# Symmetric graph step with layer norm on eight cores: x centred ahead of the work, the residual added on VectorE behind the transposes, logits and squares in another order

## The chip, the cores and the metric

The kernel runs on all 8 cores of one Trainium2 chip, one batch element on each core, with no traffic between cores. The metric is device microseconds of the slowest core; less is better.

## The reference, cut to what matters

For each batch element, with 2048 nodes, 64 channels and U of 2048 x 16:

```python
Ws  = 0.5 * (W + W.T)                 # W = adj, 2048 x 2048
K   = Ws * sigmoid(U @ U.T)
deg = maximum(K.sum(-1), 1e-12);  d = rsqrt(deg)
K   = K * d[:, None] * d[None, :]
y   = x + w_scale * (K @ x)           # x: 2048 x 64
out = (y - mean(y)) / sqrt(var(y) + 1e-5)   # over the 64 channels
```

K is symmetric, so the kernel loads and multiplies only the blocks on and above the diagonal and gets the others by transposing.

## The kernel before, in words

The 2048 nodes are 16 row tiles of 128. Row tile t needs the 128-column blocks t to 15 of `adj` and of its transpose; both lie side by side in one load, 128 KB for a block. Each row is cut (table `CUTS`) into one to three **chunks** of up to 8 blocks, numbered through the whole kernel: 136 blocks, 32 chunks. Chunks 0 to 2 are row 0, chunks 3 and 4 row 1, and so on to chunks 19 and 20, which are row 9. SyncE loads them in this order into a ring `S` of 7 slots (L286 to L307); chunk c waits until the product of chunk c - 7 is done.

Four engines work on them side by side:

- **VectorE** (L422 on) adds the two halves of a chunk (`add`, L447), then multiplies the sum with the sigmoid tile in `K` and sums the row (`multiply`, L459). From chunk `AHEAD_FROM` = 20 on it adds chunk c + 1 ahead of multiplying chunk c. When a row and all its mirrored strips are there it makes the degree (L469, L471), at a place that the table `DEGREE_LAG` sets.
- **GpSimd** makes r = degree to the power -1/2 (L333) and Z = r * x * w_scale (L335) for each row.
- **TensorE** works through the hand-written list `ORDER`: `u` transposes a quarter of U, `l` makes logits of one 128 x 512 tile (L566), `s` transposes one **strip** of up to four blocks to the mirrored place (L572), `p9` adds the products of row tile 9 to Y for both halves of the nodes (parts 0 and 1), `p11.0` those of one part (L580), `x` adds the residual x / r of two row tiles to Y by multiplying with the identity (L594), `k0` and `k1` turn a part of Y back to nodes by rows (L605), with a matrix `centre` that takes the mean over channels away.
- **ScalarE** empties the PSUM ring `BANKS` of 6 banks in the same order: sigmoid of logits (L364), copies of strips with their sums (L367); it makes x / r for the first 12 rows (L373). Behind them come the sqrt table load (L385) and the end: `take_out` (L393) copies a part of Y to SBUF, `squares` (L397, L400), `root` (L405), `normalise` (L411). VectorE sums the squares (L510) and normalises the other six tiles of a part (L527).

All engines work in order. What a strip of `ORDER` waits for is the product of the chunk that holds its blocks; what `p9` waits for is Z of row 9; what a degree waits for is that ScalarE has emptied the strips of that row. ScalarE's end in the kernel before is

```python
            take_out(0)
            take_out(1)
            squares(0)
            root(0)
            normalise(0)
            squares(1)
```

Of the kernel before, what the change touches and what calls it, by code (L numbers as in the profile page):

```python
# [23 lines left out]
u0 l1 u1 u2 l1 u3 l4 s1 l2 s1 l12 p0 l3 p1 l2 x1  # L24
l1 s1 l2 s1 l1 s4 l1 s4 p2 s1 l1 s1 l4 s2 p3 l2
x1 s1 p4 p5 x1 l1 s1 l1 s4 l1 s5 p6 p7 x1 p8 s2
p9 s5 p10 p11.0 p11.1 s3 p12.1 x1 p12.0 x1 p13.1 p13.0 x1 p14.0 p15.0 p14.1
x1 k0 p15.1 k1
# [34 lines left out]
def adjacency_resnorm_kernel(nc, x, both, U, w_scale, out):  # L63
# [95 lines left out]
    with ctx:  # L159
# [58 lines left out]
        def act_turned(i):  # L218
            return bank(NF + 2 * i)[:, 0:C * ACT_TILES[i]].rearrange("p (t c) -> p t c", c=C)

        def dve_turned(i):
            n = PARTS[i][1] - PARTS[i][0] - ACT_TILES[i]
            return bank(NF + 2 * i + 1)[:, 0:C * n].rearrange("p (t c) -> p t c", c=C)
# [426 lines left out]
```

## Time and profile before

| | |
|---|---|
| time, median of 3 runs (lowest, highest) | 86.73 us (86.58, 87.03) |
| time of the profiled execution | 87.45 us |
| its span, first to last instruction of the slowest core (core 3) | 85.3 us |
| spans of the other cores | 83.5 to 84.5 us |
| TensorE busy on core 3 | 64.4 us (76%) |
| VectorE | 57.8 us (68%) |
| ScalarE | 52.3 us (61%) |
| GpSimd | 27.9 us (33%) |
| DMA, share of 16 engines | 70.1%, 18.48 MB read |

The profile is of one execution; the profiled execution took 2.15 us more than its span. Times inside it are counted from the first instruction of the core. Busy shares are means over the whole span: the loads run at full rate for the first two thirds only, so the share says little of any one stage.

### The profile page before, as it was taken

The page shows a single profiled execution, that of the slowest core. Times are in us where ns is not written, and L with a number is a line of the kernel's source. Part 1 is how long each engine was busy: PE and PEld are TensorE (multiplying, and loading weights), DVE is VectorE, ACT ScalarE, POOL GpSimd, SP SyncE. Part 2 cuts the span into 40 slices and gives each one's busy share as a digit, 9 for nine tenths or more (in the row PEclk, how much of TensorE's full clock was granted, in tenths as well). Part 3 has the DMA queues.
Part 4 walks back from the last instruction along what each step waited for, and adds up shares of the span by engine and source line. Part 5 has one row for each costly group of instructions (what it writes and reads, how often), then busy time and mean ns, then how long its engine had stood idle before and what let it go on. Part 6 is the DMA issues. An engine that isn't in the chain of part 4 may idle for free.

```text
span 85.3 us, 1264 instructions; the slowest of 8 cores (83.5 to 85.3 us)
## 1 busy us (share of the span) xinstructions
PE 64.4 (76%) x352; PEld 36.1 (42%) x352; DVE 57.8 (68%) x147; ACT 52.3 (61%) x159; POOL 27.9 (33%) x47
## 2 busy tenths in 40 slices
PE   0058945101999999999996999999999999996200
PEld 0037722002863269828341399443383344363100
DVE  4780569959879987749997899979999313001660
ACT  6353999500898889999990279940469191116640
POOL 6600080007280091522609018255468332000000
PEclk9999997555589999999999999999999999999975
DMA  1888999999999999999999999997570000000033
GB/s 25 158 198 271 279 348 348 305 327 351 303 343 360 343 326 309 338 326 349 319 277 331 351 347 308 309 301 192 164 164 22 0 8 4 0 0 0 0 123 123
DMA packets 5334, 19.08 MB, mean 224 GB/s; under 512 B 720, under 2 KB 1360, under 8 KB 5072
## 3 DMA queue, kind: packets, MB, share of 16 engines
q1 hardware_dynamic: 5328, 19.01, 70.1%
q8 instruction: 3, 0.05, 0.3%
q14 instruction: 3, 0.02, 0.1%
HBM read 18.48 MB, written 0.52 MB: 223 GB/s over the span
## 4 chain that ended last, share of the span: by engine, by line
DMA 36%; PE 36%; DVE 13%; SPq 4%; issue 3%; ACT 3%; POOL 2%; DVEq 0%
DMA S<-both 36%; PE Y L580 23%; PE BANKS L572 9%; DVE S L447 5%; DVE K L459 3%; SPq L293 2%; PE Y L594 2%; DVE sq_sum L510 1%; POOL r L333 1%; PE BANKS L605 1%; POOL Z L335 1%; ACT S L397 1%; ACT S L393 1%; SPq L301 1%; PE BANKS L566 1%
## 5 line engine op out<-in xcount | busy, mean ns | idle before, releaser
L580 PE MATMUL Y<-K,Z 128*64 128x512 f32 x128 | 30.6, 601 | 0.8 <-POOL Z L335 0.8
L447 DVE TENSOR_TENSOR S<-S 128x512 f32<-128x512 f32 (+7 forms) x32 | 23.3, 727 | 7.0 <-DMA S<-both 6.9
L459 DVE CUSTOM_DVE_ANT_0 K<-K,S 128x512 f32<-128x512 f32 (+7 forms) x32 | 24.7, 773 | 3.5 <-ACT K L364 1.8
L367 ACT ACTIVATE K<-BANKS 128x512 f32<-128x512 f32 (+3 forms) x37 | 19.1, 555 | 12.7 <-PE BANKS L572 12.7
L333 POOL TENSOR_TENSOR r<-deg_c,minus_half 128x1 f32<-128x1 f32 (+1 forms) x15 | 14.0, 930 | 33.6 <-DVE deg_c L471 33.6
L572 PE MATMUL BANKS<-ident,K 128*128 128x128 f32 x120 | 16.9, 282 | 6.6 <-DVE deg_parts L459 5.6
L364 ACT ACTIVATE K<-BANKS 128x512 f32<-128x512 f32 (+3 forms) x40 | 18.9, 558 | 4.1 <-PE BANKS L566 4.1
L572 PEld LDWEIGHTS BANKS<-ident,K 128*128 128x128 f32 x120 | 13.4, 142 | 12.2 <-issue 8.9
L566 PE MATMUL BANKS<-right,left 128*128 128x512 f32 (+3 forms) x40 | 14.9, 470 | 2.1 <-ACT right L360 1.1
L580 PEld LDWEIGHTS Y<-K,Z 128*64 128x64 f32 x128 | 8.1, 136 | 13.2 <-issue 10.1
L566 PEld LDWEIGHTS BANKS<-right,left 128*128 128x128 f32 x40 | 8.3, 230 | 6.6 <-ACT K L364 3.0
L367 ACT ACTIVATION_READ_ACCUMULATOR K<-BANKS 128x1 f32 x37 | 8.9, 244 | 0.0
L335 POOL TENSOR_TENSOR Z<-XW,r 128x64 f32<-128x64 f32 (+1 forms) x15 | 7.9, 524 | 1.2
L553 PE MATMUL BANKS<-ident,K 128*128 128x128 f32 x16 | 4.0, 416 | 4.8 <-DVE K L438 4.8
L510 DVE TENSOR_REDUCE sq_sum<-S 128x6 f32<-128x384 f32 x2 | 1.1, 552 | 7.7 <-ACT S L397 7.7
L553 PEld LDWEIGHTS BANKS<-ident,K 128*128 128x128 f32 x16 | 3.2, 220 | 5.1 <-issue 5.1
L373 ACT ACTIVATE XR<-X,r_inverse 128x64 f32<-128x64 f32 x12 | 3.7, 392 | 2.2 <-POOL r_inverse L342 2.2
L393 ACT ACTIVATE S<-Y 128x512 f32<-128x512 f32 x2 | 1.2, 598 | 6.3 <-PE Y L580 6.3
L325 POOL TENSOR_TENSOR XW<-X,ws 128x1024 f32<-128x1024 f32 x1 | 1.9, 1893 | 7.3 <-DMA X<-x 7.3
L469 DVE TENSOR_REDUCE deg<-deg_parts 128x1 f32<-128x9 f32 (+1 forms) x15 | 2.3, 156 | 2.6 <-ACT K L367 2.5
L594 PEld LDWEIGHTS Y<-ident,XR 128*64 128x64 f32 x32 | 2.1, 136 | 4.2 <-issue 3.8
L594 PE MATMUL Y<-ident,XR 128*64 128x128 f32 x32 | 3.2, 279 | 0.0
(41 smaller groups left out, 34.3 us busy)
## 6 DMA issues: line engine op xcount, KB each, us to landing
S<-both SPq DMA_DIRECT2D x5, 768.0 KB, 16.6
S<-both SPq DMA_DIRECT2D x5, 640.0 KB, 14.7
S<-both SPq DMA_DIRECT2D x6, 512.0 KB, 10.9
S<-both SPq DMA_DIRECT2D x3, 896.0 KB, 14.6
S<-both SPq DMA_DIRECT2D x2, 1024.0 KB, 16.0
S<-both SPq DMA_DIRECT2D x5, 256.0 KB, 6.2
S<-both SPq DMA_DIRECT2D x2, 384.0 KB, 9.4
X<-x SPq DMA_DIRECT2D x1, 512.0 KB, 8.6
```

What stands on the lines that cost most here:

```text
L333: pool.tensor_tensor(r[:, own], deg_c[:, own], minus_half.broadcast_to([P, t1 - t0]), ALU.pow).then_inc(r_made, 1)
L335: pool.tensor_tensor(Z[:, own, :], XW[:, own, :], by_node(r, t0, t1), ALU.mult).then_inc(z_made, t1 - t0)
L364: act.activation(K[:, t, blocks(j0, j1)], bank(i)[:, blocks(0, j1 - j0)], ACT.Sigmoid).then_inc(bank_emptied, 1)
L367: act.activation(K[:, j, blocks(a, b)], bank(i)[:, blocks(0, b - a)], ACT.Copy, accum_out=deg_parts[:, j, MOST_PIECES + g:MOST_PIECES + g ...
L373: act.activation(XR[:, t, :], X[:, t, :], ACT.Copy, scale=r_inverse[:, t:t + 1]).then_inc(act_divided, 1)
L447: dve.tensor_tensor(S[:, c % NS, 0:w], S[:, c % NS, 0:w], S[:, c % NS, w:2 * w], ALU.add).then_inc(dve_added, 1)
L459: dve.tensor_tensor_reduce(out=own, in0=own, in1=S[:, c % NS, 0:P * (j1 - j0)], scale=1.0, scalar=0.0, op0=ALU.mult, op1=ALU.add, accum_ou ...
L553: last = pe.transpose(bank(i)[:, blocks(n, n + 1)], M[:, QB * q + n, :], ident[:, :])
L566: pe.matmul(bank(i)[:, blocks(0, j1 - j0)], left[:, blocks(t, t + 1)], right[:, blocks(j0, j1)], start=True, stop=True).then_inc(bank_fill ...
L572: last = pe.transpose(bank(i)[:, blocks(n, n + 1)], K[:, t, blocks(j, j + 1)], ident[:, :])
L580: last = pe.matmul(Y[C * h:C * (h + 1), k, 0:n1 - n0, :], Z[:, t, :], columns[:, h, n0:n1, :], start=(t == 0), stop=(t == T - 1))
L594: pe.matmul(Y[C * h:C * (h + 1), k, at, :], XR[:, 2 * n + h, :], ident[:, :], start=False, stop=False)
```

## The change

Four things change together.

1. x is loaded in two pieces of 8 row tiles. VectorE sums each over the channels behind the products of chunks 0 and 1, GpSimd makes the mean and takes it away (ahead of its work for rows 0 and 1), and the pass that made x * w_scale is gone; w_scale is now a scale in `take_out`.
2. TensorE adds no residual and needs no `centre`: `turn` is four plain transposes to one bank. VectorE adds the turned bank and x / r to a tile `H` in SBUF (`add_residual`), and all that follows reads `H`.
3. `ORDER` puts 33 of the 40 logits tiles ahead of `p0` (20 before), and the strips and products stand in another order. `CUTS` makes 28 chunks of the 136 blocks: row 10 is one chunk (chunk 21, six blocks, 768 KB), rows 12 to 15 one each. `AHEAD_FROM` = 99 means that no chunk is added ahead.
4. ScalarE squares part 0 ahead of the copy of part 1.

```diff
-CUTS = ((7, 12), (9,), (10,), (10,), (10,), (11,), (11,), (12,), (12,), (13,), (12,), (14,), (14,), (14,), (15,), ())
+CUTS = ((7, 9), (8,), (10,), (10,), (11,), (11,), (11,), (11,), (12,), (13,), (), (14,), (), (), (), ())
-X_AFTER = 0
+X_PIECES = ((0, 8), (8, 16))
+X_AFTER = (0, 0)
+X_SUMS_AFTER = (0, 1)
+X_CENTRED_AFTER = (0, 1)
-DEGREE_LAG = (1, 0, 1, 1, 0, 1, 3, 1, 1, 0, 2, 2, 1, 1, 3, 0)
-AHEAD_FROM = 20
+DEGREE_LAG = (0, 2, 1, 1, 1, 1, 1, 3, 1, 0, 1, 1, 1, 2, 1, 1)
+AHEAD_FROM = 99
...
+        H = S[:, 3, 0:T * C].rearrange("p (t c) -> p t c", c=C)
...
-            pool.tensor_tensor(XW[:, :, :].rearrange("p t c -> p (t c)"), X[:, :, :].rearrange("p t c -> p (t c)"),
-                               ws.broadcast_to([P, T * C]), ALU.mult).then_inc(xw_made, 1)
...
+            def centre_piece(n):
...
+                pool.wait_ge(x_summed, n + 1)
+                pool.tensor_scalar(x_mean[:, own], x_sum[:, own], 1.0 / C, None, ALU.mult).then_inc(x_scaled, 1)
+                pool.wait_ge(x_scaled, n + 1)
+                pool.tensor_tensor(X[:, own, :], X[:, own, :], by_node(x_mean, t0, t1), ALU.subtract).then_inc(x_centred, 1)
...
-                act.activation(YT[:, t0 // 2:t1 // 2, :], Y[:, i, 0:(t1 - t0) // 2, :], ACT.Copy).then_inc(yt_copied, 1)
+                act.activation(YT[:, t0 // 2:t1 // 2, :], Y[:, i, 0:(t1 - t0) // 2, :], ACT.Copy, scale=ws[:, 0:1]).then_inc(yt_copied, 1)
...
-                act.wait_ge(y_turned, i + 1)
-                act.activation(SQ[:, rest_of(i), :], dve_turned(i), ACT.Square).then_inc(squared, 1)
+                act.wait_ge(added, i + 1)
+                act.activation(SQ[:, rest_of(i), :], H[:, rest_of(i), :], ACT.Square).then_inc(squared, 1)
...
             take_out(0)
+            squares(0)
             take_out(1)
-            squares(0)
             root(0)
...
+                for n in range(len(X_PIECES)):
+                    if c == X_SUMS_AFTER[n]:
+                        own = slice(*X_PIECES[n])
+                        dve.wait_ge(x_loaded[n], 16)
+                        dve.tensor_reduce(x_sum[:, own], X[:, own, :], AX.X, ALU.add).then_inc(x_summed, 1)
...
+            def add_residual(i):
+                own = slice(*PARTS[i])
+                dve.wait_ge(y_turned, i + 1)
+                dve.tensor_tensor(H[:, own, :], turned(i), XR[:, own, :], ALU.add).then_inc(added, 1)
...
+            add_residual(0)
             squares(0)
             variances(0)
             scales(0)
             normalise(0)
+            add_residual(1)
             squares(1)
...
-            def residual(n):
...
-                for h in range(2):
-                    pe.matmul(Y[C * h:C * (h + 1), k, at, :], XR[:, 2 * n + h, :], ident[:, :], start=False, stop=False)
...
-                    last = pe.matmul(to, YT[:, n, :], centre[:, :], start=True, stop=True)
+                    last = pe.transpose(bank(NF + i)[:, blocks(n - n0, n - n0 + 1)], YT[:, n, :], ident[:, :])
```

Where instructions now stand, at three places. The first is **TensorE around the first product `p0`** (L580 before, L593 after; L566 and L579 are logits, L572 and L585 strips). Before:

```order
L572 MATMUL BANKS<-ident,K 128x128 x2
L566 MATMUL BANKS<-right,left 128x256
L566 MATMUL BANKS<-right,left 128x512 x3
L566 MATMUL BANKS<-right,left 128x128
L566 MATMUL BANKS<-right,left 128x512 x6
L566 MATMUL BANKS<-right,left 128x384
L580 MATMUL Y<-K,Z 64x512 x4
```

After the change:

```order
L579 MATMUL BANKS<-right,left 128x512 x4
L579 MATMUL BANKS<-right,left 128x384
L579 MATMUL BANKS<-right,left 128x512
L579 MATMUL BANKS<-right,left 128x256
L585 MATMUL BANKS<-ident,K 128x128 x2
L593 MATMUL Y<-K,Z 64x512 x4
```

The strip of two blocks, which waits for row 1, now stands behind the logits and not ahead of twelve of them.

The second is **TensorE from the products of row 9 to the end**: `p8 p9 s5 p10 p11.0 s4`, then the last nine half products around `k0`.

```order
L593 MATMUL Y<-K,Z 64x512 x8
L585 MATMUL BANKS<-ident,K 128x128 x19
L593 MATMUL Y<-K,Z 64x512 x6
L585 MATMUL BANKS<-ident,K 128x128 x6
L593 MATMUL Y<-K,Z 64x512 x14
L603 MATMUL BANKS<-ident,S 128x128 x4
L593 MATMUL Y<-K,Z 64x512 x4
L603 MATMUL BANKS<-ident,S 128x128 x4
```

Before:

```order
L572 MATMUL BANKS<-ident,K 128x128 x5
L580 MATMUL Y<-K,Z 64x512 x2
L594 MATMUL Y<-ident,XR 64x128 x2
L580 MATMUL Y<-K,Z 64x512 x2
L594 MATMUL Y<-ident,XR 64x128 x2
L580 MATMUL Y<-K,Z 64x512 x4
L594 MATMUL Y<-ident,XR 64x128 x2
L580 MATMUL Y<-K,Z 64x512 x6
L594 MATMUL Y<-ident,XR 64x128 x2
L605 MATMUL BANKS<-centre,S 128x128 x4
L580 MATMUL Y<-K,Z 64x512 x2
L605 MATMUL BANKS<-centre,S 128x128 x4
```

Behind the last strips stood eight half products (two matmuls each), four residual pairs and a turn; now there are nine half products and a turn, and `k0` has two half products behind it instead of one.

The third is **VectorE at the end of row 9 and the start of row 10** (L447 and L446 add, L459 and L458 multiply, L469 and L468 make the degree). Before:

```order
L447 TENSOR_TENSOR S<-S 128x384
L447 TENSOR_TENSOR S<-S 128x256
L459 ISA K,deg_parts<-K,S 128x384
L459 ISA deg_parts 128x1
L469 TENSOR_REDUCE deg<-deg_parts 128x1
L471 TENSOR_SCALAR deg_c<-deg 128x1
```

After the change:

```order
L446 TENSOR_TENSOR S<-S 128x384
L458 ISA K,deg_parts<-K,S 128x384
L458 ISA deg_parts 128x1
L468 TENSOR_REDUCE deg<-deg_parts 128x1
L470 TENSOR_SCALAR deg_c<-deg 128x1
L446 TENSOR_TENSOR S<-S 128x768
```

The add of the next chunk, now three times as long, stands behind the degree of row 9 and no longer ahead of the product.

## Rows read from the trace of the kernel before

**Rows 1.** All cores: span and mean granted TensorE clock, the slowest core

```profile
core 3: 85.3 us, clock 0.921
```

**Rows 2.** Chain that ended last, core 3: start us, us, what

```profile
53.84 3.58 PE Y L580 x16
57.42 0.22 PE Y L594 x4
...
62.08 2.00 PE BANKS L572 x17
...
67.67 0.70 PE BANKS L572 x5
...
75.40 1.09 PE BANKS L605 x8
...
77.54 0.60 ACT S L393
```

**Rows 3.** Timeline of TensorE, core 3: start us, us, operation, [idle before <-releaser]

```profile
20.90 0.66 PE L572 MATMUL BANKS<-ident,K 128*128 128x128 f32 x2 [5.57 <-DVE deg_parts L459]
...
25.21 1.94 PE L580 MATMUL Y<-K,Z 128*64 128x512 f32 x8
```

**Rows 4.** Who waited for whom: engine line <- releaser: us in total, times, longest

```profile
DVE S L447 <- DMA S<-both: 6.9, 9, 2.0
```

**Rows 5.** Timeline of VectorE, core 3: chunks 0, 6, 13, 15 and 20

```profile
11.43 2.43 DVE L459 CUSTOM_DVE_ANT_0 K<-K,S 128x896 f32<-128x896 f32 x1 [1.81 <-ACT K L364]
...
26.37 0.96 DVE L447 TENSOR_TENSOR S<-S 128x768 f32<-128x768 f32 x1
27.48 0.96 DVE L459 CUSTOM_DVE_ANT_0 K<-K,S 128x768 f32<-128x768 f32 x1
...
44.68 0.82 DVE L459 CUSTOM_DVE_ANT_0 K<-K,S 128x640 f32<-128x640 f32 x1
...
48.01 0.82 DVE L447 TENSOR_TENSOR S<-S 128x640 f32<-128x640 f32 x1 [0.20 <-DMA S<-both]
...
56.50 1.11 DVE L447 TENSOR_TENSOR S<-S 128x384 f32<-128x384 f32 x2 [0.52 <-DMA S<-both]
57.53 0.55 DVE L459 CUSTOM_DVE_ANT_0 K<-K,S 128x384 f32<-128x384 f32 x1
```

**Rows 6.** Timeline of GpSimd, core 3: r and Z of row 9, Z of rows 14 and 15

```profile
58.55 0.97 POOL L333 TENSOR_TENSOR r<-deg_c,minus_half 128x1 f32<-128x1 f32 x1 [1.80 <-DVE deg_c L471]
59.60 0.48 POOL L335 TENSOR_TENSOR Z<-XW,r 128x64 f32<-128x64 f32 x1
...
70.57 0.40 POOL L335 TENSOR_TENSOR Z<-XW,r 128x128 f32<-128x128 f32 x1
```

**Rows 7.** Groups by line and shape: busy us, mean ns of one | idle before, releaser

```profile
L373 ACT ACTIVATE XR<-X,r_inverse 128x64 f32<-128x64 f32 x12 | 3.7, 392 | 2.2 <-POOL r_inverse L342 2.2
...
L527 DVE TENSOR_TENSOR S<-BANKS,rstd 128x384 f32<-128x384 f32 x2 | 1.1, 558 | 0.1
...
L411 ACT ACTIVATE S<-BANKS,rstd 128x64 f32<-128x64 f32 x4 | 1.0, 311 | 0.5 <-DVE rstd L522 0.5
```

**Rows 8.** Timeline of ScalarE, core 3: squares of part 0 and of part 1

```profile
78.03 0.48 ACT L397 ACTIVATE S<-BANKS 128x384 f32<-128x384 f32 x1
...
78.71 0.22 ACT L400 ACTIVATION_READ_ACCUMULATOR S<-BANKS 128x1 f32 x1
...
80.38 0.49 ACT L397 ACTIVATE S<-BANKS 128x384 f32<-128x384 f32 x1
```

**Rows 9.** DMA issues: operation, count, KB each, median us from issue to landing

```profile
S<-both SPq DMA_DIRECT2D x5, 768.0 KB, 16.6
```

**Rows 10.** Windows, core 3: us; PE, PEld, DVE, ACT, POOL busy; PEclk; DMA share; GB/s

```profile
10.00:14.00 4.00, 1.91 (x8) 1.07 (x7) 2.57 (x3) 3.93 (x9) 1.89 (x1) 0.98 0.98 326
...
22.00:24.00 2.00, 2.00 (x7) 1.61 (x6) 1.54 (x5) 2.00 (x7) 0.53 (x1) 0.50 0.93 304
24.00:26.00 2.00, 2.00 (x10) 1.11 (x10) 1.86 (x2) 2.00 (x5) 1.24 (x3) 0.97 0.99 354
```

More of the change, by code:

```diff
@@ L11 @@
 ROWS_PER_GROUP = (4, 4, 4, 2, 1, 1)
-CUTS = ((7, 12), (9,), (10,), (10,), (10,), (11,), (11,), (12,), (12,), (13,), (12,), (14,), (14,), (14,), (15,), ())
+CUTS = ((7, 9), (8,), (10,), (10,), (11,), (11,), (11,), (11,), (12,), (13,), (), (14,), (), (), (), ())
 MOST_BLOCKS = 8
-X_AFTER = 0
+X_PIECES = ((0, 8), (8, 16))
+X_AFTER = (0, 0)
+X_SUMS_AFTER = (0, 1)
+X_CENTRED_AFTER = (0, 1)
 ORDER = """
[L24 to L28, printed above, removed]
+u0 l1 u1 u2 u3 l12 s1 l20 s1 p0 l3 s1 p1 s4 l1 s2
+l1 s6 l1 p2 s1 p3 s1 p4 s1 p5 s2 p6 s7 p7 s1 l1
+p8 p9 s5 p10 p11.0 s4 p11.1 p12.0 p12.1 p13.0 p14.0 p15.0 p13.1 k0
+p14.1 p15.1 k1
 """
 BATCHES = (1,) * 14 + (2,)
-DEGREE_LAG = (1, 0, 1, 1, 0, 1, 3, 1, 1, 0, 2, 2, 1, 1, 3, 0)
-AHEAD_FROM = 20
+DEGREE_LAG = (0, 2, 1, 1, 1, 1, 1, 3, 1, 0, 1, 1, 1, 2, 1, 1)
+AHEAD_FROM = 99
 PART_ENDS = (8,)
@@ L114, in adjacency_resnorm_kernel @@
             PE_ORDER += [("products", (k, int(number))) for k in range(NPARTS)]
-    assert next(tiles_left, None) is None and next(strips_left, None) is None and next(pairs_left, None) is None
+    assert next(tiles_left, None) is None and next(strips_left, None) is None
     products_order = [what for kind, what in PE_ORDER if kind == "products"]
@@ L138, in fills_before_divide @@
     def fills_before_divide(n):
-        scaled_at = min(i for i, (kind, what) in enumerate(PE_ORDER) if kind == "products" and what[1] == 2 * n + 1)
-        return max(fills_until(scaled_at), fills_until(PE_ORDER.index(("residual", n))) - DIVIDE_AHEAD)
+        return fills_until(min(i for i, (kind, what) in enumerate(PE_ORDER) if kind == "products" and what[1] == 2 * n + 1))
     BATCH = [(sum(BATCHES[:b]), sum(BATCHES[:b + 1])) for b in range(len(BATCHES))]
@@ L216, in blocks, with turned @@
             return slice(P * j0, P * j1)
[L218 to L223, printed above, removed]
+        def turned(i):
+            n = PARTS[i][1] - PARTS[i][0]
+            return bank(NF + i)[:, 0:C * n].rearrange("p (t c) -> p t c", c=C)
         def rest_of(i):
@@ L242, in adjacency_resnorm_kernel @@
         ws_loaded = sem("ws_loaded")
-        x_loaded = sem("x_loaded")
+        x_loaded = [sem(f"x_loaded{n}") for n in range(len(X_PIECES))]
+        x_summed = sem("x_summed")
+        x_scaled = sem("x_scaled")
+        x_centred = sem("x_centred")
         ident_made = sem("ident_made")
@@ L268, in adjacency_resnorm_kernel @@
         y_turned = sem("y_turned")
-        centre_made = sem("centre_made")
+        added = sem("added")
         squared = sem("squared")
@@ L493, in _ @@
                 multiply(c)
+                for n in range(len(X_PIECES)):
+                    if c == X_SUMS_AFTER[n]:
+                        own = slice(*X_PIECES[n])
+                        dve.wait_ge(x_loaded[n], 16)
+                        dve.tensor_reduce(x_sum[:, own], X[:, own, :], AX.X, ALU.add).then_inc(x_summed, 1)
                 done = degrees_due(c + 2 if AHEAD_FROM <= c < NCH - 1 else c + 1, c + 1, done)
@@ L526, in normalise @@
                 dve.wait_ge(rstd_made, i + 1)
-                dve.tensor_tensor(OUT[:, own, :], dve_turned(i), by_node(rstd, own.start, own.stop), ALU.mult).then_inc(dve_normed, 1)
+                dve.tensor_tensor(OUT[:, own, :], H[:, own, :], by_node(rstd, own.start, own.stop), ALU.mult).then_inc(dve_normed, 1)
             divide_last()
             dve.wait_ge(eps_made, 1)
+            dve.wait_ge(act_divided, ACT_ROWS)
+            dve.wait_ge(dve_divided, 1)
+            add_residual(0)
             squares(0)
@@ L611, in _ @@
                     products(*what)
-                elif kind == "residual":
-                    residual(what)
                 elif kind == "turn":
```

50 lines of the change are left out of this document (17 added, 33 removed).

## The prediction, made before the changed kernel ran

> **What bounds the kernel now.** I read the spans first [rows 1]: core 3 ends last, at 85.3 us, inside an execution of 87.45 us. That is 0.72 above the median of 86.73; what I work out on core 3 I take off the median, since the 2.15 us around the span stay.
>
> Next the chain that ended last [rows 2]. From 53.84 us on it names TensorE and nothing else until ScalarE copies part 1 of Y at 77.54. A run of four half products x 2 parts, 16 records, takes 3.58 us: 0.895 us for a half product. A residual pair takes 0.22, a run of 17 transposes 2.00, so 0.118 each, in short runs 0.14 (0.70 for 5). The last strips end at 68.37 (67.67 + 0.70); call this time T. From T to 77.52 TensorE has no gap. So the loads, which run at full rate for two thirds of the span, don't set the end: TensorE carries a backlog.
>
> Where does the backlog come from? From TensorE's timeline [rows 3]: it stood idle 5.57 us until 20.90, since a strip of row 1 stood ahead of twelve logits, and first multiplied Z at 25.21. VectorE, in contrast, waits for loads again and again, nine times, 6.9 us [rows 4]. It is near its bound and so are the loads.
>
> **The change part by part.**
>
> *Logits forward.* Thirteen logits leave the stretch behind p0. ScalarE has to empty all 33 in turn, so I take the start of p0 as it was, 25.21 us [rows 3]; what is gained is that these logits aren't in TensorE's way later, and nothing that sets the end hangs on p0. TensorE will then catch up with VectorE and wait for rows. So the end of the last strips, T, is no longer the backlog's but that of the chain over row 9, whose Z comes late, and I follow that chain.
>
> Chunk 20, the last of row 9, was added from 56.50, when it landed [rows 5]. Now the next add doesn't stand ahead of its product: add 0.56 and a gap of 0.14 instead of the 1.03 to 57.53, 0.33 us earlier. Degree, r and Z follow as they did, Z ending at 60.08 before [rows 6], so at 59.75 now. Behind it in the order stand p9 (2 x 0.895), 19 transposes (19 x 0.118 = 2.24), p10 and p11.0 (3 x 0.895), and the last strips, 6 transposes at 0.14 = 0.84: 7.6 us, T = 67.4.
>
> But the strips behind p9 need chunks 21, 22 and 23. Chunk 21 is six blocks and VectorE has nothing else to do until it lands. Between 48.01 and 56.50, two adds that waited for their loads [rows 5], 19 blocks landed, 0.447 us each; six more make 2.7, so chunk 21 lands at 59.2. A six-block chunk takes VectorE 1.99 us (26.37 to 28.36: add, gap of 0.15, product) [rows 5]; chunk 22 ends near 62.45, the strips that need it start 0.6 late, and T is 67.95. The lower end is 67.4 (it has landed by 58.2, when VectorE is free), and between these I take 67.6: **0.77 us** earlier than 68.37.
>
> *VectorE's own cost.* Four chunks fewer save four gaps and four reads of the accumulator; no add ahead costs the 0.24 (gap of 0.15 and an overlap of 0.09) for each of the seven chunks from 21 on, 1.7 us. Two sums over x of 512 elements are 0.7 each. The sums and the centring lie before 25 us, where VectorE waits for loads anyhow [rows 4]. GpSimd's centring touches as many elements as the pass it replaces; while that ran, the product of chunk 0 took 2.43 us [rows 5] where others of its size take 1.09. If it happens again, 1.3 us, the waits for loads still cover it. Without that cover it would be 2.7 us on the chain of rows. By these steps chunk 26 is multiplied between 66.3 and 67.2, ahead of T. The degree of row 13 now waits for the first of the last strips, with chunk 27 and the degree of rows 14 and 15 queued behind it on VectorE, and p14 waits for them: Z came 2.6 us behind T before (70.97) [rows 6]; now p14.0 starts 0.895 x 4 = 3.6 behind T. It fits by about a us.
>
> *From T to the end of the products.* Before, 9.15 us: eight half products, four residual pairs, a turn of 1.09. Now nine half products (8.06; one more, since p11.1 stands behind the strips) and a turn of four transposes, about 0.5: 8.56. **0.6 us** less. Taking the residual off TensorE alone is 0.88 of it, the turn 0.55.
>
> *From the products to the end.* Before, 7.78 us: copy of part 1 at 77.54, and only then the squares of part 0 (78.03 to 78.93), and squares of part 1 at 80.38, 4.92 us from the end [rows 8]. Now part 0 is copied, turned and added while TensorE still has k0 and two half products to do. The new add is 512 elements from PSUM; no row shows it. A product of 384 elements from PSUM took 0.558 [rows 7]: no less than that, and scaled by the elements no more than 0.744. I take 0.70, since part of an operation's time doesn't grow with it. With the count starting at the end of p15.0: k0 turned by 1.45, added by 2.2, squared by 3.15 at the old pace. The products end at 3.2, so the copy of part 1 would hardly wait.
>
> Here a price speaks against the change: ScalarE now reads SBUF in squares and normalise. The same scaled copy of 128x64 took 0.392 us from SBUF and 0.311 from PSUM [rows 7], 0.08 more. Three squares make 0.24, and the copy of part 1 starts 0.2 behind the products. The Trainium skill says the same sign with a smaller size (VectorE: DVE Perf Modes, the section on the TRN2 errata): 224 cycles of fixed cost from SBUF against 172 from PSUM on ScalarE, an estimate of 0.04 us an operation at the 1.2 GHz of that page. By it the forecast would be 0.1 us lower.
>
> Then root, reciprocal and normalise of part 0 (1.0 us, as in the chain before), the add of part 1 behind them on VectorE (0.7), and 4.92 + 0.1 to the end: 7.65. **0.1 us** less: what the squares of part 0 save by going first, the add and SBUF take back. Bounds: 7.3, with no cost for SBUF, and 8.1, with the add at its upper end in both parts and 0.08 for each of the five ScalarE operations of part 1.
>
> The sum: 0.77 + 0.6 + 0.1 = 1.5, **85.2 us** against 86.73.
>
> **The rivals.**
>
> *A longer gain.* Core 3 was late because its loads were; the other cores span 83.5 to 84.5. Where chunks 20 and 21 are on time, T follows chunk 26, 66.3, and the strips behind it, 66.8: 0.8 more than I take, 84.4; with the end at its lower bound 84.0.
>
> *The logits move and the end doesn't.* ScalarE, or the last rows on VectorE without adding ahead (the 1.7 us), set T where it is, 68.4. Then 0.6 and a bit remain, less an end at its upper bound, 0.3: 86.4. For it: by the upper bound above chunk 26 is done only at 67.2, and anything more on VectorE moves T. Against: that leaves 1.2 us to 68.4, and in it there is nothing that I haven't counted.
>
> *Half clock in the middle.* In 10 to 14 us TensorE was busy 1.91 of 4 us, and the granted clock then went to 0.50, the level of 1.2 GHz; it was back by 24 to 26, after some three us of unbroken work from 20.90 [rows 10, 3]. With the change TensorE will wait between 41 and 49 us, since each of three strips needs the first chunk of a new row (products done at 45.50, and the like) [rows 5] and only a product of 1.79 stands between them. If the clock goes there, three us of the run behind it move half as much, 1.55 us lost. Its slack ahead of Z of row 9 is 0.85 (p6 at 50.2 and 8.7 us of work to 58.9). So 0.7 more: 85.9; twice over, 87.4. The Trainium skill tells of such a course (TensorE: Matmul & The Clock Gate, the section on HAM oscillation): a loop that waits for loads between short runs is throttled each time and starts cold. Before 26 us this trace agrees, at 0.50; no row here shows it later, where gaps were under a us.
>
> *Slower: the big chunk lands late.* Chunk 21 can be issued only when chunk 14's product is done, near 47.8 us. The nearest row in size, 768 KB, says 16.6 us from issue to landing [rows 9]: 64.4. All seven chunks behind it wait with it on VectorE, and T moves by a us for each us past 59. From 60.8 on the gain is gone; at 62.5, half way, it is 88.3, at 64.4 it is 90.2. Against it: that median is of chunks issued into a ring of larger ones, and the pace of landing near 56 us gives 59.2. Before, the chunks in this place were small.
>
> **How the numbers follow.** A difference under about 0.5% (0.43 us) can't be told from none. Forecast 0.50; longer gain 0.16; the end doesn't move 0.12; half clock 0.12; late landing 0.10. Faster by over 0.5% (under 86.3): the first two, most of the clock's and a little of the third, 0.76. Slower: late landing and the clock twice over, 0.11. No change 0.13. The range has to hold 8 in 10: from 84.0, the longer gain at its bound, to 86.6, which takes in the end that doesn't move and one loss of clock.
>
> **What would show it.** T by the last transposes of strips near 67.6 on the slowest core, 9 half products behind it and no gap; TensorE idle, for VectorE or Z, between 41 and 50 us and ahead of p9; no matmul with XR; the last squares of part 1 some 2.7 us behind the end of the products. It would be wrong if VectorE waits over a us for chunk 21, if PEclk falls behind 40 us, or if T to the end takes as long as before.

## The result, and the profile after

The changed kernel takes **84.2 us** (median of 4 runs, 83.86 to 84.78) against 86.88 of the kernel before on the same chip: 0.9693 of its time, 95% interval 0.9618 to 0.9768. The gain is 2.7 us, where 1.5 had been forecast. Ratios and medians below are of undisturbed executions alone (of e7 three of seven, of e5 eight of eleven, of e3, e8, e11 and e12 three of four, of the others all); beside them I give the span of a core, averaged over the eight cores of all those executions, since it scatters least: 83.75 us before (11 runs beside the first experiments), 81.36 after.

Spans of the cores after, against [rows 1]:

```profile
core 1: 82.0 us, clock 0.984
...
core 4: 80.4 us, clock 0.986
```

Core 1 ends last. Its chain, the view of [rows 2], from the load of chunk 21 on (its first two lines):

```profile
45.94 10.92 DMA S<-both
56.89 1.00 DVE S L446
...
60.39 2.12 PE BANKS L585 x16
62.52 2.73 PE Y L593 x12
65.24 0.81 PE BANKS L585 x6
66.05 6.16 PE Y L593 x28
72.22 0.66 PE BANKS L603 x4
72.87 1.89 PE Y L593 x8
74.79 0.69 ACT S L399
...
76.40 0.61 DVE S L515
77.04 0.53 ACT S L403
```

Three stretches can be set against [rows 2]. The last strips end at 66.05 (T) where they ended at 68.37. From T to the end of the products there are 8.71 us (66.05 to 74.76), before 9.15: 28 records in 6.16 us, a turn of 0.66, 8 more in 1.89; no matmul with x / r is left. And from there to the end of the span 7.24, before 7.78. Over all cores T is 64.4 to 66.0, mean 65.2; before it was 66.6 to 68.4, mean 67.2, and core 3, on which the prediction was worked out, was the latest by a us. The two executions aren't equally typical: the cores of the profiled one before span 84.2 in the mean, 0.5 above the 83.75 of all runs, those of the one after 81.3, 0.1 below. The 2.15 us around the span, which the prediction kept, were 2.8 after (84.78 against 82.0), so that the slowest core gained 3.3 there and the time 2.7.

What releases TensorE is seen in its timeline on core 1, the view of [rows 3]:

```profile
24.27 1.94 PE L593 MATMUL Y<-K,Z 128*64 128x512 f32 x8
...
48.06 1.06 PE L585 MATMUL BANKS<-ident,K 128*128 128x128 f32 x8 [0.99 <-DVE deg_parts L458]
...
56.10 3.65 PE L593 MATMUL Y<-K,Z 128*64 128x512 f32 x16
...
60.39 2.12 PE L585 MATMUL BANKS<-ident,K 128*128 128x128 f32 x16 [0.16 <-DVE deg_parts L458]
```

p0 starts at 24.27, 0.94 earlier than in [rows 3]. TensorE now waits again and again for rows, 0.99 us for the longest behind 40 us, and 0.3 to 2.0 us in all on the cores from there to T. The granted clock is 1.00, the level of 2.4 GHz, on every core from 40 us to T.

VectorE on core 1 and on core 5, the view of [rows 5]. First core 1, chunks 20 and 21, the degree of row 13, and the first add of x / r:

```profile
54.25 0.55 DVE L446 TENSOR_TENSOR S<-S 128x384 f32<-128x384 f32 x1
...
56.89 0.98 DVE L446 TENSOR_TENSOR S<-S 128x768 f32<-128x768 f32 x1 [0.97 <-DMA S<-both]
...
66.00 0.16 DVE L468 TENSOR_REDUCE deg<-deg_parts 128x1 f32<-128x9 f32 x1 [0.99 <-ACT K L373]
...
73.01 0.69 DVE L515 TENSOR_TENSOR S<-BANKS,XR 128x512 f32<-128x512 f32 x1 [3.93 <-PE BANKS L603]
```

Core 5, chunks 20 and 21:

```profile
53.61 0.56 DVE L446 TENSOR_TENSOR S<-S 128x384 f32<-128x384 f32 x1
...
55.30 0.96 DVE L446 TENSOR_TENSOR S<-S 128x768 f32<-128x768 f32 x1
```

Chunk 21 had landed when VectorE was free on cores 0, 2 and 5; elsewhere VectorE waited 0.2 to 0.4 us for it, on core 1 0.97. Its add starts between 55.1 and 56.9, not at 59.2.

### The profile page after: what moved, and what is told of

Same layout as the page of the kernel before. It is cut to its first block, busy times and chain, and to the rows that moved or that the text cites. A ratio compares the mean times of both kernels' runs of the same rounds, so it can differ in the third digit from the quotient of the medians.

```text
span 82.0 us, 1179 instructions; the slowest of 8 cores (80.4 to 82.0 us)
## 1 busy us (share of the span) xinstructions
PE 64.9 (79%) x312; PEld 32.6 (40%) x312; DVE 58.7 (72%) x135; ACT 52.9 (65%) x159; POOL 31.2 (38%) x50
## 4 chain that ended last, share of the span: by engine, by line
DMA 32%; DVE 30%; PE 21%; ACT 8%; issue 5%; ACTq 0%; DVEq 0%
DMA S<-both 29%; PE Y L593 13%; DVE S L446 12%; DVE K L458 10%; PE BANKS L585 4%; DMA UN<-U 3%; PE BANKS L566 2%; ACT right L366 2%; ACT left L367 2%; DVE x_sum L497 1%; PE BANKS L579 1%; DVE right L440 1%; ACT S L399 1%; PE BANKS L603 1%; DVE S L515 1%
## 5 line engine op out<-in xcount | busy, mean ns | idle before, releaser
L593 PE MATMUL Y<-K,Z 128*64 128x512 f32 x128 | 30.1, 602 | 2.2 <-POOL Z L338 2.2
L446 DVE TENSOR_TENSOR S<-S 128x896 f32<-128x896 f32 (+7 forms) x28 | 23.7, 848 | 4.8 <-DMA S<-both 4.8
L458 DVE CUSTOM_DVE_ANT_0 K<-K,S 128x896 f32<-128x896 f32 (+7 forms) x28 | 22.8, 813 | 5.0 <-ACT K L370 2.6
L335 POOL TENSOR_TENSOR r<-deg_c,minus_half 128x1 f32<-128x1 f32 (+1 forms) x15 | 15.0, 1002 | 24.6 <-DVE deg_c L470 24.5
L585 PE MATMUL BANKS<-ident,K 128*128 128x128 f32 x120 | 16.3, 278 | 2.3 <-DVE deg_parts L458 2.0
L579 PE MATMUL BANKS<-right,left 128*128 128x512 f32 (+3 forms) x40 | 16.4, 462 | 1.7 <-DVE right L440 1.0
L585 PEld LDWEIGHTS BANKS<-ident,K 128*128 128x128 f32 x120 | 13.1, 140 | 10.6 <-issue 8.2
L593 PEld LDWEIGHTS Y<-K,Z 128*64 128x64 f32 x128 | 8.1, 136 | 15.5 <-issue 11.7
L579 PEld LDWEIGHTS BANKS<-right,left 128*128 128x128 f32 x40 | 7.6, 195 | 10.0 <-ACT K L370 6.8
L566 PE MATMUL BANKS<-ident,K 128*128 128x128 f32 x16 | 3.8, 422 | 4.4 <-DVE K L437 4.4
L338 POOL TENSOR_TENSOR Z<-X,r 128x64 f32<-128x64 f32 (+1 forms) x15 | 6.5, 433 | 1.2
L327 POOL TENSOR_SCALAR x_mean<-x_sum 128x8 f32<-128x8 f32 x2 | 1.4, 678 | 10.6 <-DVE x_sum L497 10.6
L566 PEld LDWEIGHTS BANKS<-ident,K 128*128 128x128 f32 x16 | 3.3, 223 | 4.6 <-issue 4.6
L515 DVE TENSOR_TENSOR S<-BANKS,XR 128x512 f32<-128x512 f32 x2 | 1.4, 687 | 3.9 <-PE BANKS L603 3.9
L329 POOL TENSOR_TENSOR X<-X,x_mean 128x512 f32<-128x512 f32 x2 | 3.4, 1692 | 0.2
L399 ACT ACTIVATE S<-Y,ws 128x512 f32<-128x512 f32 x2 | 1.4, 687 | 3.1 <-PE Y L593 3.1
L468 DVE TENSOR_REDUCE deg<-deg_parts 128x1 f32<-128x9 f32 (+1 forms) x15 | 2.3, 157 | 1.1 <-ACT K L373 1.0
L367 ACT ACTIVATE left<-BANKS 64x512 fp32r<-64x512 f32 x4 | 2.4, 592 | 1.0 <-PE BANKS L566 0.9
```

The source lines that it names most:

```text
L335: pool.tensor_tensor(r[:, own], deg_c[:, own], minus_half.broadcast_to([P, t1 - t0]), ALU.pow).then_inc(r_made, 1)
L338: pool.tensor_tensor(Z[:, own, :], X[:, own, :], by_node(r, t0, t1), ALU.mult).then_inc(z_made, t1 - t0)
L367: act.activation(left[0:UR, own], bank(i)[0:UR, :], ACT.Copy).then_inc(bank_emptied, 1)
L446: dve.tensor_tensor(S[:, c % NS, 0:w], S[:, c % NS, 0:w], S[:, c % NS, w:2 * w], ALU.add).then_inc(dve_added, 1)
L458: dve.tensor_tensor_reduce(out=own, in0=own, in1=S[:, c % NS, 0:P * (j1 - j0)], scale=1.0, scalar=0.0, op0=ALU.mult, op1=ALU.add, accum_ou ...
L566: last = pe.transpose(bank(i)[:, blocks(n, n + 1)], M[:, QB * q + n, :], ident[:, :])
```

## The experiments

All kernels but e2 are edits of the changed kernel; e2 is an edit of the kernel before. The table gives what the runs left; the last columns are means over the cores of the profiled execution: T, T to the end of the products, and from there to the end of the span.

| kernel | median us | ratio to before, interval | mean span | T | to products' end | to the end |
|---|---|---|---|---|---|---|
| before | 86.88 | 1 | 83.75 | 67.2 | 9.1 | 8.0 |
| after | 84.2 | 0.9693 (0.9618, 0.9768) | 81.36 | 65.2 | 8.7 | 7.4 |
| e1 | 85.4 | 0.9852 (0.9796, 0.9907) | 82.26 | 66.4 | 7.8 | 8.0 |
| e2 | 86.9 | 1.0028 (0.9981, 1.0075) | 83.77 | 65.5 | 10.0 | 8.0 |
| e3 | 88.6 | 1.0182 (1.0092, 1.0272) | 84.78 | 69.1 | 8.7 | 7.4 |
| e4 | 85.3 | 0.9824 (0.9765, 0.9884) | 82.44 | 66.5 | 8.7 | 7.3 |
| e5 | 85.8 | 0.9929 (0.9888, 0.9970) | 82.93 | 65.5 | 8.7 | 8.9 |
| e6 | 84.1 | 0.9740 (0.9692, 0.9788) | 81.20 | 65.4 | 8.7 | 7.4 |
| e7 | 85.6 | 0.9903 (0.9838, 0.9967) | 82.86 | 66.7 | 8.7 | 7.4 |
| e8 | 87.9 | 1.0163 (1.0104, 1.0222) | 84.69 | 68.5 | 8.7 | 7.4 |
| e9 | 84.1 | 0.9709 (0.9658, 0.9759) | 81.47 | 65.5 | 8.7 | 7.3 |
| e11 | 84.4 | 0.9719 (0.9642, 0.9796) | 81.68 | 65.5 | 8.7 | 7.5 |
| e12 | 84.2 | 0.9669 (0.9565, 0.9773) | 81.60 | 65.9 | 8.7 | 7.3 |

**e1 and e2: the arithmetic alone, the tables alone.** In e1 the changed kernel has the tables of before:

```diff
-CUTS = ((7, 9), (8,), (10,), (10,), (11,), (11,), (11,), (11,), (12,), (13,), (), (14,), (), (), (), ())
+CUTS = ((7, 12), (9,), (10,), (10,), (10,), (11,), (11,), (12,), (12,), (13,), (12,), (14,), (14,), (14,), (15,), ())
-DEGREE_LAG = (0, 2, 1, 1, 1, 1, 1, 3, 1, 0, 1, 1, 1, 2, 1, 1)
+DEGREE_LAG = (1, 0, 1, 1, 0, 1, 3, 1, 1, 0, 2, 2, 1, 1, 3, 0)
-AHEAD_FROM = 99
+AHEAD_FROM = 20
-... u3 l12 s1 l20 s1 p0 l3 s1 p1 s4 ... p8 p9 s5 p10 p11.0 s4 p11.1 ... k0 p14.1 p15.1 k1
+... u3 l4 s1 l2 s1 l12 p0 l3 p1 l2 l1 s1 ... p8 s2 p9 s5 p10 p11.0 p11.1 s3 p12.1 ... p14.1 k0 p15.1 k1
```

> The changed kernel's arithmetic (x centred, the residual added on VectorE, plain transposes, squares of part 0 first) with the chunk, degree and order tables of the kernel before; only the residual's places in the order are gone. If the two halves of the change are separate, the backlog of TensorE stays but shrinks: the last strips (T) end 0.5 to 0.9 us earlier, four residual pairs and the dearer turn leave the way behind T (1.4 us), and the end grows by 0.2 since only one half product hides the work on part 0: about 85.0 us against 86.9. Rival, the gain is all in order and chunks: 86.3 or more. Rival, the gain is all in the arithmetic: 84.2.

In e2 the kernel before has the opposite edits of these four tables (with its `x` put where the rows are there).

> The kernel before with the chunk, degree and order tables of the changed one; the eight residual pairs stand in that order behind p3, p5, p7, p9, p11.1, p12.1, p13.1 and p14.1. If order and chunks free TensorE of its backlog, T is near 65.5 as in the changed kernel (2 us earlier than before), but behind it stand nine half products, four residual pairs and the dear turn, 0.9 us more than before: about 85.8 us. Rival, order and chunks do nothing alone, since the residual fills what they free: 86.7 or more. Rival, they do it all: 84.4.

The arithmetic alone gives 1.5 us (83.75 to 82.26 in the mean span), the tables alone nothing, both together 2.4. So 0.9 us of the gain belongs to neither.

The T of the table makes e2 look better than it was, 1.7 us earlier than before: its profiled execution was the fastest of ten (83.5 in the mean of the cores against 83.77), and the one before a long one. A fairer estimate takes the two last columns off the mean span: T is then 66.6 before, 66.4 in e1, 65.8 in e2 and 65.3 after. By it the tables alone bring T forward by 0.8, and the residual pairs and one more half product behind it (10.0 us) eat 0.9; the expectation of 85.8 for e2 was wrong, and so was, by this estimate, that of a T 0.5 to 0.9 earlier for e1. The stretch to the products' end adds up: 1.3 less in e1 and 0.9 more in e2 make the 0.4 less of both. The end doesn't: 8.0 in e1 and in e2, 7.4 with both, and that is 0.6 of the 0.9. ScalarE on core 1 of e1, the copy of part 1:

```profile
74.70 0.67 ACT L396 ACTIVATE S<-Y,ws 128x512 f32<-128x512 f32 x1
```

There the products end at 73.94 and the copy starts 0.76 later, since ScalarE is still at the squares of part 0; the order of before has one half product behind `k0`. With two behind it, in the changed kernel, it starts 0.05 behind the products (74.79 against 74.74). So squaring part 0 first pays in full only with the place that the new order gives to `k0`.

**e4: the logits back.** Only the order of logits differs from the changed kernel:

```diff
-u0 l1 u1 u2 u3 l12 s1 l20 s1 p0 l3 s1 p1 s4 l1 s2
-l1 s6 l1 p2 s1 p3 s1 p4 s1 p5 s2 p6 s7 p7 s1 l1
+u0 l1 u1 u2 l1 u3 l4 s1 l2 s1 l12 p0 l3 s1 p1 l2 s4 l2 s2
+l2 s6 l1 p2 s1 l5 p3 l2 s1 p4 l1 s1 p5 l1 s2 p6 l1 s7 p7 s1
```

> The changed kernel with the logits where the kernel before had them (20 ahead of p0, the others between the strips up to p6); strips and products keep the changed order. If logits forward took the backlog away, TensorE has 13 logits more behind p0, 3.4 us at 0.26, and T comes 0.8 to 1.5 us later: 85.0 to 85.7. Rival, the waits of the changed kernel behind 26 us (some 4 us on core 1) hold these logits anyway: 84.2 to 84.5, and then the gain is the chunks' and the residual's.

T moves to 66.5 and TensorE waits 0.12 us at most on any core from 40 us to T: the backlog of [rows 2] is back, 1.1 us of the mean span. Logits forward do what the prediction said they do.

**e3, e8 and e7: the other tables.** e3 undoes `CUTS`, `DEGREE_LAG` and `AHEAD_FROM` as in the diff of e1 and keeps the order; e8 undoes `DEGREE_LAG` and `AHEAD_FROM`; e7 only `AHEAD_FROM`.

> The changed kernel with the 32 chunks of the kernel before, its degree places and its adding ahead from chunk 20. If the order of logits is what took the backlog away, this stays within 0.4 us of the changed kernel, 84.2 to 84.6. Rival, the larger late chunks (ring kept full to the end, the load rate no longer falling from 57 us on) gave the gain that I had not counted: 85 us or more, with T later by 0.8 or more.

> The changed kernel with the places of the degrees and the adding ahead of before, but with its own chunks. With the chunks of before as well, the time was 88.6: on all cores VectorE then waited 1.4 to 3.7 us in the degree of row 9 and 1.9 in that of row 13 for ScalarE's strips. Theory 1 (the places of the degrees did it: VectorE stands in a degree while a chunk is ready): 86.5 or more. Theory 2 (the sizes and number of the chunks did it, by their load order and their costs): 84.0 to 85.0.

> The changed kernel with chunks added ahead of the product of the one before from chunk 20 on, as before the change. The prediction said that adding ahead costs 0.24 us for each of seven chunks, 1.7 us in all on VectorE, and puts row 9's Z 0.33 later. Theory 1 (VectorE's chain of chunks 21 to 27 sets the last strips): 85.0 to 85.9. Theory 2 (VectorE waits for loads, and then for the first of the last strips, so that most of it is covered): within 0.4 of the changed kernel, 83.9 to 84.6.

e3 overthrew what I held then: with the old tables the new order is slower than the kernel before. e8 has nearly the same loss, so it isn't the chunks. TensorE on core 0 of e8, and below it VectorE's waits on core 4:

```profile
50.27 1.94 PE L593 MATMUL Y<-K,Z 128*64 128x512 f32 x8 [1.70 <-POOL Z L338]
...
67.58 0.30 PE L585 MATMUL BANKS<-ident,K 128*128 128x128 f32 x1 [0.96 <-DVE deg_parts L458]
```

```profile
DVE deg L468 <- ACT K L373: 5.2, 4, 2.8
```

Two places of degrees show. Row 6's stands one chunk later (`DEGREE_LAG` 3 instead of 1), so its Z comes late: p6 waits 1.5 to 1.9 us for it on every core, and starts at 50.27 on core 0, where it started at 48.03 in the changed kernel. Row 13's stands too early: it waits for its strips with the product of chunk 26 behind it, and the last strip waits 0.96 us for that product on every core. VectorE stands 5.2 us in degrees on core 4, whose clock fell (see below), and 3.3 to 3.9 on the cores whose clock stayed, against 1.0 to 1.7 in the changed kernel. T is 1.7 later than in e7, which has the changed kernel's places of degrees, and 1.2 on the five cores whose clock stayed; what each of the two places is worth alone, no run shows. e7 itself loses 1.5; its VectorE on core 0, chunks 20 and 21:

```profile
54.09 0.55 DVE L446 TENSOR_TENSOR S<-S 128x384 f32<-128x384 f32 x1
55.75 0.96 DVE L446 TENSOR_TENSOR S<-S 128x768 f32<-128x768 f32 x1 [1.10 <-DMA S<-both]
56.62 0.55 DVE L458 CUSTOM_DVE_ANT_0 K<-K,S 128x384 f32<-128x384 f32 x1
```

The add of chunk 21 waits 1.10 us for its load, and the product of chunk 20, ready since 54.64, stands behind it until 56.62. Row 9's Z and p9 come a us later (p9 at 58.62 on core 0, 57.54 in the changed kernel); on every core p9 waits 0.7 to 1.8 us for Z, in the changed kernel 0.34 at most. The time is the one that theory 1 gave, but by luck: it turned round what the prediction had said, which counted 0.24 a chunk as the price of not adding ahead. What costs is a wait for a load put ahead of the product that the chain needs.

On four cores of e3 (0, 4, 5 and 7) and three of e8 (1, 4 and 6) something more happened. TensorE on core 0 of e3, and the windows there (columns as in [rows 10]):

```profile
48.09 1.48 PE L585 MATMUL BANKS<-ident,K 128*128 128x128 f32 x8 [2.08 <-DVE deg_parts L458]
50.29 3.68 PE L593 MATMUL Y<-K,Z 128*64 128x512 f32 x8 [0.73 <-POOL Z L338]
53.91 3.67 PE L585 MATMUL BANKS<-ident,K 128*128 128x128 f32 x25
```

```profile
44.00:48.00 4.00, 2.01 (x10) 0.48 (x8) 3.34 (x7) 1.05 (x4) 0.11 (x1) 1.00 1.01 356
48.00:52.00 4.00, 3.18 (x12) 1.63 (x14) 3.79 (x12) 1.38 (x4) 2.70 (x5) 0.57 0.98 327
52.00:56.00 4.00, 4.00 (x19) 2.33 (x16) 3.35 (x11) 0.93 (x3) 1.46 (x2) 0.57 0.99 311
56.00:60.00 4.00, 4.00 (x28) 2.38 (x28) 0.85 (x4) 3.63 (x15) 0.46 (x1) 1.00 0.39 113
```

TensorE stood idle 2.08 us, and 0.73 more behind a short run; the granted clock then was 0.57 in these two windows, between its levels of 2.4 and 1.2 GHz, and p6 took 3.68 us where it takes 1.94, the strips behind it 3.67 where they take 2.95. It was back in the window from 56. The four cores on which the clock fell span 85.8 to 86.8 us, the other four 83.3 to 84.6. This is the rival of the half clock as the prediction described it, with 1.74 us lost in p6 and 0.72 in the strips against 1.55 worked out; in the changed kernel it doesn't happen, and its longest wait behind 40 us is 0.99. The length of the waits alone doesn't tell when it comes: on core 2 of e3 two waits of 1.81 and 1.15 us in the same places left the clock at 1.00, on core 5 two of 1.23 and 1.15 didn't. It is the course of which the Trainium skill tells (TensorE: Matmul & The Clock Gate, the section on HAM oscillation), where a loop waits for loads between short runs.

**e6 and e11: the size of the late chunks.**

```diff
 e6:
-... (12,), (13,), (), (14,), (), (), (), ())
+... (12,), (13,), (12,), (14,), (), (), (), ())
 e11:
+... (12,), (13,), (12,), (14,), (14,), (14,), (15,), ())
-DEGREE_LAG = (0, 2, 1, 1, 1, 1, 1, 3, 1, 0, 1, 1, 1, 2, 1, 1)
+DEGREE_LAG = (0, 2, 1, 1, 1, 1, 1, 3, 1, 0, 1, 1, 1, 4, 1, 1)
```

> The changed kernel with chunk 21 (row 10, six blocks) cut into two chunks of 2 and 4 blocks. The prediction had the landing of this chunk set the last strips. Theory now: it lands early enough (VectorE waited 0 to 1 us for it on the profiled cores, and the rest of the path is set by the work behind it), so the cut changes nothing by more than 0.3 us: 83.9 to 84.5. Rival 1: its landing sets the end; then VectorE starts on 2 blocks about 1 us earlier and the time falls by 0.5 or more, to 83.7 or less. Rival 2: large chunks are what keeps the ring of loads full; one chunk more brings the loads of rows 11 to 15 later, 84.7 or more.

> The changed kernel with rows 10, 12, 13 and 14 cut in two again as before the change (32 chunks; the degree of row 13 keeps its place behind the product of row 14). The prediction had chunks 20 and 21 land at the pace of the kernel before, and the last strips wait for them. Theory 1 (the larger late chunks keep the ring of loads full): from 55 to 60 us the loads fall from 286 GB/s (mean of the cores) to about the 253 that both kernels with the late chunks of before show, four more chunks cost VectorE a gap and a read of the accumulator each, the last strips end 0.5 to 1 us later, 84.7 to 85.3. Theory 2 (the loads have slack: VectorE and TensorE set the last strips, and cutting row 10 alone moved nothing): 84.0 to 84.5, the loads slower at 55 to 60 us or not.

Core 1 after and in e11 (the second fence), the view of [rows 10]:

```profile
55.00:60.00 5.00, 5.00 (x26) 1.73 (x22) 3.78 (x11) 2.15 (x11) 1.31 (x5) 1.00 0.91 302
```

```profile
55.00:60.00 5.00, 5.00 (x27) 2.08 (x26) 4.33 (x17) 1.89 (x10) 2.60 (x5) 1.00 0.79 207
```

The mean of the cores from 55 to 60 us is 286 GB/s after, 304 in e6, 237 in e11, 252 before: large late chunks do load faster, those of rows 12 to 14 and not that of row 10. But in e11 T is only 0.3 later and the time 0.2 longer, in e6 T 0.2 later and the time the same, no more than the executions scatter. So the loads have slack behind 55 us; half of theory 1 held, and its consequence didn't.

**e5: the squares late again.**

```diff
             take_out(0)
-            squares(0)
             take_out(1)
+            squares(0)
```

> The changed kernel with the copy of part 1 put ahead of the squares of part 0 again, as ScalarE had it before the change. Theory: the shorter end comes from the squares of part 0 (three of 0.52 with a read of 0.24 each, about 2.3 us of ScalarE) going into the time in which TensorE still has the turn and two half products to do; behind the copy of part 1 they stand on the path, but part 1 can't be squared before its own copy, turn and add either, so not all of the 2.3 is lost. I expect the stretch from the last product to the end of the span at 8.5 instead of 7.3 us, the last strips where they were, time about 85.4 (85.0 to 85.8). Rival: the end is set by VectorE (adds, sums of squares, normalise) and ScalarE's order is hidden: no more than 84.4.

ScalarE on core 6:

```profile
75.03 0.69 ACT L399 ACTIVATE S<-Y,ws 128x512 f32<-128x512 f32 x1 [2.62 <-PE Y L593]
75.61 0.51 ACT L403 ACTIVATE S<-S 128x384 f32<-128x384 f32 x1
...
78.70 0.52 ACT L403 ACTIVATE S<-S 128x384 f32<-128x384 f32 x1 [0.60 <-DVE S L515]
```

The squares of part 0 start behind the copy of part 1, at 75.61, and those of part 1 at 78.70, 3.7 us behind the end of the products (75.0) and not 2.3. The end is 1.5 us longer, where 1.2 was expected, and T stays within 0.3.

**e9 and e12: tries for a faster version.** In e9 VectorE adds x / r to part 1 ahead of normalising part 0; e12 has this and row 11 as one chunk.

```diff
-            normalise(0)
             add_residual(1)
+            normalise(0)
```

> The changed kernel with VectorE adding x / r to part 1 ahead of normalising its tiles of part 0, not behind. In the profile of the changed kernel the add of part 1 starts 0.56 us behind the start of the part-0 normalise (one instruction of 0.56) although its turn is done by then or soon after. Theory (the add of part 1 stands in VectorE's queue): squares of part 1 start up to 0.5 us earlier, the stretch from the last product to the end is 6.9 to 7.1 instead of 7.3 us, time 83.8 to 84.1. Rival (the add waits for the turn of part 1 anyway, so the normalise stood in a gap and is now pushed behind): 84.2 to 84.8 and the stretch 7.3 to 7.8.

> The changed kernel with row 11 as one chunk of five blocks too (27 chunks), and with VectorE adding x / r to part 1 ahead of normalising part 0: a try for a faster version. If fewer and larger late chunks go on paying, 83.4 to 83.9, the last strips 0.3 or more earlier. If the row's two halves were what let strips start early, 84.4 to 84.9. If neither, 83.9 to 84.3: 0.1 from the add alone.

VectorE on core 6 of e9:

```profile
76.01 0.69 DVE L515 TENSOR_TENSOR S<-BANKS,XR 128x512 f32<-128x512 f32 x1 [0.41 <-PE BANKS L603]
76.62 0.55 DVE L536 TENSOR_TENSOR S<-S,rstd 128x384 f32<-128x384 f32 x1
```

The add now waits 0.41 us for the turn, which ends at about 75.95, and the squares of part 1 start 2.2 us behind the end of the products, 0.1 earlier than after: the add was held by the normalise only that long, and neither the mean span nor the median shows it. e12 is no faster either (mean span 81.60). T is later by 0.7 us in its profiled execution, but that one lies 0.3 above the mean of its runs, so whether the halves of row 11 are of use isn't shown. Neither beats the changed kernel by more than can be told.

**e10: no scale in the copies.** The kernel leaves the factor w_scale out of the copies of Y; it ran once, in 83.93 us.

```diff
-act.activation(YT[...], Y[...], ACT.Copy, scale=ws[:, 0:1])
+act.activation(YT[...], Y[...], ACT.Copy)
```

> The changed kernel without the scale operand in the copies of Y by ScalarE. It leaves out the multiplication by w_scale. Theory: the per-partition scale is what made these copies 0.69 us instead of the 0.60 of before (the same 512 elements from PSUM); expected 0.60 again, the time 0.1 lower at most. Rival: the copy is longer for another reason (VectorE reading PSUM beside it): 0.69 still.

```profile
L399 ACT ACTIVATE S<-Y 128x512 f32<-128x512 f32 x2 | 1.2, 597 | 3.1 <-PE Y L593 3.1
```

0.60 us again, so the scale with one value a partition is what costs the 0.09 (0.687 against 0.597). The Trainium skill states the same (ScalarE: Activation LUTs, the section on what a table load costs): about 93 ns for each operand that is read by partition. The trace agrees, at 0.09 us.

## Why the prediction was right in its sign and short in its size

**What logits forward do: right. What binds then: right on three cores.** e4 shows the backlog coming back. Without it TensorE waits for rows, and T is the last of these waits and TensorE's work behind it. On cores 0, 2 and 5 that wait is the one that the prediction followed, p9 for Z of row 9. TensorE on core 5:

```profile
57.57 1.94 PE L593 MATMUL Y<-K,Z 128*64 128x512 f32 x8 [0.34 <-POOL Z L338]
```

From 57.57 on, 2 x 0.895, 19 x 0.118, 3 x 0.895 and 6 x 0.14 as in the prediction make 7.56, T = 65.1, and it was 65.3. On core 1 the last wait is that of a strip at 60.39, and on the other four it lies between 46 and 54 us, 0.3 to 0.5 us for a strip or for Z of row 7; Z of row 9 was there before TensorE came to p9.

**When that chain starts: wrong.** The prediction took 56.50 for the landing of chunk 20 and 59.2 for chunk 21, both from the waits of core 3 [rows 5]. On the seven other cores of the kernel before these adds start between 54.2 and 54.9 without a wait. VectorE on core 0 of the kernel before:

```profile
54.41 0.89 DVE L447 TENSOR_TENSOR S<-S 128x384 f32<-128x384 f32 x2
```

So the late load was a matter of that core in that execution. After, chunk 20 is added at 53.0 to 54.3 on every core, 2.2 us or more ahead of the forecast. The term T, 0.77 us, was mis-sized by this: on the slowest core of the profiled executions it was 2.3, in the mean of their cores 2.0, and about 1.3 by the estimate over all executions (66.6 to 65.3). The pace of 0.447 us a block, taken from a stretch with two waits, put chunk 21 too late by 2.3 to 4.1 us. What the prediction called a longer gain, 84.4 to 84.0 with 0.16 of the chance, is what came, though not by its mechanism alone: the last strips don't follow chunk 26 (its product ends at 63.9 on core 5, they start at 64.4) but TensorE's own run behind p9; on core 1 they follow chunk 21, as forecast, from 56.89. T is about half of what was missing, not all: of the 2.4 us of the mean span T has about 1.3 (forecast 0.77), the stretch to the products' end 0.4 (0.6) and the end 0.6 (0.1).

**VectorE's cost.** Two sums of x take 0.68 each (0.7 was said), the degree of row 13 waits 1.0 to 1.3 us for the first of the last strips, and Z of rows 14 and 15 comes 0.9 ahead of p14.0, as said. The waits for loads that were to cover the sums weren't there: behind chunk 0 VectorE waits for no load before 23 us on any core, and still p0 came earlier. That adding ahead saves 1.7 by its chunk prices was the wrong account: it would cost 1.5 us here, but by one wait ahead of one product (e7). That the places of the degrees are worth 1.8 us of the mean span (e8 against e7, with the clock that fell on three cores) was in no term; the prediction took them as they came.

**T to the end of the products:** forecast 8.56, measured 8.70; the turn takes 0.66 and not 0.5. Right but for that.

**The end: the second term that was mis-sized.** Forecast 7.65, measured 7.24 on core 1; the gain is 0.6 in the mean of the cores (8.0 to 7.4), where 0.1 was said. The prediction's own terms, with 0.60 for the copy, add up to 7.5. The add takes 0.69 (0.70 was said). Groups of ScalarE after, against [rows 7, 8] and the lines below them:

```profile
L399 ACT ACTIVATE S<-Y,ws 128x512 f32<-128x512 f32 x2 | 1.4, 687 | 3.1 <-PE Y L593 3.1
...
L417 ACT ACTIVATE S<-S,rstd 128x64 f32<-128x64 f32 x4 | 1.2, 340 | 0.5 <-DVE rstd L531 0.5
...
L403 ACT ACTIVATE S<-S 128x384 f32<-128x384 f32 x2 | 1.0, 524 | 2.2 <-DVE S L515 2.2
```

```profile
L393 ACT ACTIVATE S<-Y 128x512 f32<-128x512 f32 x2 | 1.2, 598 | 6.3 <-PE Y L580 6.3
...
L397 ACT ACTIVATE S<-BANKS 128x384 f32<-128x384 f32 x2 | 1.0, 488 | 0.0
```

From SBUF the squares of 384 elements take 0.036 us more than from PSUM (0.524 against 0.488), the scaled copy 0.029 more (0.340 against 0.311), not the 0.08 of [rows 7]. Their reads of the accumulator became shorter, 0.186 against 0.221, so the squares as a whole cost nothing more. The estimate of 0.04 from the Trainium skill (VectorE: DVE Perf Modes, the section on the TRN2 errata) agrees in these two; the squares of 64 elements, 0.240 against 0.236, show almost nothing of it. The row that I chose, x / r in the middle of the kernel, takes 0.368 in the changed kernel in the same place, so part of its price wasn't the source; what it was stays open. Against that, the scale in the copies, 0.09 each, was left out of the sum. The squares of part 1 start 2.3 us behind the products, where 2.7 was said; e5 shows that squaring part 0 first is worth 1.5 us here, where the prediction let the add and SBUF take nearly all of it back.

**The rivals.** The logits moved and the end did too. The half clock came in e3 and e8 and not in the change. The late landing of chunk 21 cost core 1 a us of VectorE's time and no core the 3 us that it needed; its two times, 88.3 and 90.2, are 0.4 too low by the rule beside them, a us for each us past 59.

## What to carry to other kernels

Work out a chain on the core that is typical, and read the row on which it starts on several cores: a wait that one core shows in one execution is no pace. In engines that work in order, an instruction that may wait (an add for its load, a degree for its strips) is priced by what stands behind it, not by its duration. Tables tuned together move together: each half of this change was worth less alone, and two tables put back made it slower than before. And before two profiles are set against each other, see how far each execution lies from the mean of its kernel: here that was 0.6 us of the 2 that T seemed to gain.

## What the runs showed of the hardware beside this

The two passes in which GpSimd takes the mean away weren't alike. GpSimd on core 1 after, and below it VectorE there (L446 add, L458 multiply):

```profile
14.55 1.30 POOL L329 TENSOR_TENSOR X<-X,x_mean 128x512 f32<-128x512 f32 x1
...
22.08 2.09 POOL L329 TENSOR_TENSOR X<-X,x_mean 128x512 f32<-128x512 f32 x1
```

```profile
14.52 0.42 DVE L458 CUSTOM_DVE_ANT_0 K<-K,S 128x256 f32<-128x256 f32 x1
...
20.59 1.31 DVE L446 TENSOR_TENSOR S<-S 128x1024 f32<-128x1024 f32 x1
22.04 1.23 DVE L458 CUSTOM_DVE_ANT_0 K<-K,S 128x1024 f32<-128x1024 f32 x1
...
23.19 2.06 DVE L446 TENSOR_TENSOR S<-S 128x1024 f32<-128x1024 f32 x1
```

The second pass took 2.09 us instead of 1.30, and the add that begins within it 2.06, where the add of the same size before it took 1.31. Both passes begin beside a multiply and end 0.9 us behind its end (14.94 and 23.27), and the add ends 1.1 us behind the second pass: in these rows the one seems to wait until the other is through. VectorE next waits for a load at 34.1 us there, 0.81 us, about what the add lost; whether that made it up on every core, no run shows. The Trainium skill tells why two such operations don't run side by side (SBUF — State Buffer, the section on who interferes with whom): GpSimd's reads and VectorE's second input from SBUF go through one shared interface. These rows agree; no run here took the pass away.
